# Query and key rotation taken from the raw projection in PSUM, the norms applied later, with a new instruction order

### What does this kernel compute?

```python
h = layernorm(x) * (1 + ca) + sa
x = x + ga * scan_block(h)           # tanh, sigmoid gates, a scan over tokens, layer norm
h = layernorm(x) * (1 + cb) + sb
x = x + gb * ffn(h)                  # two layers of this:

q, k, v = split(shift_token(x) @ wqkv)       # 8 heads of 64
q = q / clip(norm(q), 1e-12) * q_scale
k = k / clip(norm(k), 1e-12) * k_scale
q = q * cos * scale + rotate_half(q) * sin * scale
k = k * cos / scale + rotate_half(k) * sin / scale
attn = softmax(mask(8 * q @ k.T))            # window 64: own and previous window
x = x + (attn @ v) @ wo
x = x + geglu(layernorm(shift_token(x)))     # 128 -> 2 x 341 -> 128
```

### What was edited?

`qk_n` and its step are gone. The cosine and sine products read raw q and k from PSUM, on VectorE only (16 tiles each, of which 6 and 4 were there before); they wait for the square and no longer for the Newton step. The add runs on GpSimd for 10 tiles (5 before). A new step, `k_unit`, multiplies the rotated k by its inverse norm (12 tiles on GpSimd, 4 on VectorE). q's inverse norm is the scale of the exponentials, and a small new VectorE step, `s_bias`, multiplies the negated maximum by it. `qk_u` and `rn` have two buffers, by the unit's parity. The order lists are new on every engine: filler steps fall from 27 to 16 products; copies move from VectorE to ScalarE (v 7 to 2 tiles on VectorE, k 7 to 5, attention output 8 to 4); two table loads are added on ScalarE.

```diff
-        mod_mm.0@0+6 outer_mm.0@1 b_T0.0@0 gate_mm.0@2 b_z.0@1 b_x.0@3 b_T0.1@4 b_dtmm.0@3+1 b_x.1@2 b_T0.2@1
-        b_z.1@0 b_dtmm.1@2 b_x.2@3 b_z.2@0 b_dtmm.2@3 b_mean1.0@3+3 b_var1.0@3+3 b_T0.3@0 b_x.3@3+1 b_z.3@1
-        b_dtmm.3@3+1 b_mean2.0@1 b_mean1.1@0 b_mean1.2@3 b_var2.0@0 b_var1.1@1 b_var1.2@3 b_mean1.3@2
-        b_mean2.1@3+3 q_proj0.0@1 b_mean2.2@3 q_proj1.0@4 b_var2.1@3 v_proj1.0@0 b_var2.2@6 v_proj0.0@3
-        b_var1.3@6 v_proj1.1@6+3 q_proj1.1@0 q_proj0.1@5 q_proj1.2@3 v_proj0.1@2 v_proj1.2@7 v_proj0.2@2
-        kT_mm1.0@0+6 qT_mm1.0@1 kT_mm0.0@5 qT_mm0.0@1 b_mean2.3@0 s_mm1.0@5 s_mm0.0@0 q_proj0.2@5 kT_mm1.1@0
-        qT_mm1.1@1 qT_mm0.1@0 pT_mm11.0@1 pT_mm10.0@0 kT_mm0.1@1 pT_mm01.0@0 pT_mm00.0@1 s_mm1.1@3 oT_mm0.0@1
...
+        mod_mm.0@0+6 outer_mm.0@1 b_T0.0@0 gate_mm.0@2 b_x.0@3 b_z.0@4 b_T0.1@5 b_dtmm.0@3 b_x.1@1 b_z.1@4
+        b_dtmm.1@1 b_mean1.0@1+3 b_var1.0@1+1 b_T0.2@4 b_x.2@1 b_T0.3@0 b_z.2@2 b_mean2.0@3 b_dtmm.2@1
+        b_var2.0@1+1 b_mean1.1@3 b_var1.1@1+3 b_x.3@3 q_proj0.0@4 b_mean2.1@1 b_mean1.2@3 q_proj1.0@6 b_dtmm.3@0
+        b_var2.1@1 b_z.3@3 b_var1.2@2 v_proj0.0@0 qT_mm0.0@2+2 v_proj1.0@0 q_proj1.1@4 b_mean2.2@1 q_proj0.1@6
+        qT_mm1.0@1 kT_mm0.0@2 b_var2.2@4 v_proj1.1@5 s_mm0.0@3 kT_mm1.0@1 v_proj0.1@0 s_mm1.0@1 q_proj0.2@5
+        qT_mm1.1@7 q_proj1.2@3 pT_mm01.0@0 pT_mm00.0@1 kT_mm0.1@2 v_proj0.2@0 v_proj1.2@7 qT_mm0.1@1 pT_mm11.0@2
...
+        b_hB.0 b_scan.2 b_xn1.1 b_x1.1 b_g.2 b_dev1.2 b_dev2.1 rot_u0.0 qk_ss0.0 rot_w0.0 qk_clip0.0 rot0.0
+        rot_u1.0 qk_ss1.0 qk_na0.0 b_x1.2 qk_nb0.0 rot_w1.0 qk_clip1.0 qk_nc0.0 qT0.0 b_dev2.2 rot_u1.1 rot_w1.1
+        qk_na1.0 qk_ss0.1 qk_nb1.0 qk_clip0.1 qk_nc1.0 qk_ss1.1 rot_u0.1 s_max0.0 rot_w0.1 qk_clip1.1 s_bias0.0
+        qk_na0.1 rot0.1 qk_nb0.1 s_max1.0 b_w.3 s_bias1.0 qk_nc0.1 s_rec0.0 b_a.3 s_norm0.0 qk_na1.1 b_scan.3
...
     "gpsimd": """
-        rot_set.0 b_xh.0 b_xh.1 b_xh.2 rot_set.1 b_xh.3 b_xn1.2 b_xn2.1 b_xn1.3 rot_w0.0 rot_u1.0 rot_w1.1
-        rot_u0.1 rot_u1.1 rot0.1 s_norm0.0 rot_w1.2 rot_u1.2 b_xn2.3 rot_u0.2 s_norm1.1 s_norm0.1 c_z.0 rot_w1.3
-        rot_w0.3 rot1.3 rot0.3 s_norm1.2 c_z.1 rot_w1.4 rot_u0.4 rot_u1.4 s_norm0.3 c_z.2 rot_w1.5 rot_u0.5
-        rot_w0.5 s_norm1.4 c_z.3 rot_w1.6 rot_u1.6 rot_w0.6 rot1.6 s_norm0.5 s_norm1.5 rot_w0.7 rot_u0.7
-        rot_w1.7 rot1.7 s_norm0.6 c_z.4 s_norm0.7 c_z.5 c_z.6 c_z.7""",
+        b_xh.0 b_xh.1 rot_set.0 b_xn2.1 b_xh.2 b_xn1.2 rot1.0 k_unit0.0 k_unit1.0 b_xn2.2 rot1.1 s_norm1.0
+        b_xh.3 rot1.2 rot0.2 k_unit1.1 b_xn1.3 s_norm0.1 k_unit1.2 c_z.0 s_norm1.1 k_unit0.3 rot_set.1 s_norm0.3
+        k_unit1.3 rot0.4 c_z.1 k_unit0.4 s_norm1.3 c_z.2 s_norm0.4 rot1.5 rot0.5 c_z.3 k_unit0.5 k_unit1.5
+        rot1.6 rot0.6 s_norm0.5 s_norm1.5 k_unit1.6 rot1.7 c_z.4 s_norm0.6 k_unit0.7 k_unit1.7 c_z.5 c_z.6 c_z.7""",
...
-    "q_proj0": "qk_n0", "q_proj1": "qk_n1", "v_proj0": "v_sb0", "v_proj1": "v_sb1",
+    "q_proj0": "rot_w0", "q_proj1": "rot_w1", "v_proj0": "v_sb0", "v_proj1": "v_sb1",
...
-        rn = sb("rn", [128, TILES, 2 * HEADS])
+        rn = sb("rn", [128, 2, TILES, 2 * HEADS])
         nwt = sb("nwt", [128, TILES, 2 * HEADS])
-        qk_n = sb("qk_n", [128, TILES, 2 * INNER])
-        qk_u = sb("qk_u", [128, TILES, 2 * INNER])
+        qk_u = sb("qk_u", [128, 2, TILES, 2 * INNER])
         qk_w = sb("qk_w", [128, TILES, 2 * INNER])
...
-                pe.wait_ge(sig[f"rot{t}"], u + 1)
+                pe.wait_ge(sig[f"{'rot' if which == 0 else 'k_unit'}{t}"], u + 1)
                 for c in range(PAIRS):
                     o = INNER * which + 128 * c
-                    last = nc.tensor.transpose(pairs(name, u)[:, c, :], qk_u[:, t, o:o + 128], idf[:])
+                    last = nc.tensor.transpose(pairs(name, u)[:, c, :], qk_u[:, u % 2, t, o:o + 128], idf[:])
...
             def norm_exp(u, t):
                 act.wait_ge(sig[f"qk_ln{t}"], u + 1)
-                if u >= 1:
-                    act.wait_ge(sig[f"qk_n{t}"], u)
-                f(rn[:, t, :], lnss[:, t, :], ACT.Exp, scale=-0.5, bias=biases[:, 1:2]).then_inc(sig[f"qk_r{t}"], 1)
+                if u >= 2:
+                    act.wait_ge(sig[f"k_unit{t}"], u - 1)
+                    act.wait_ge(sig[f"s_exp{t}"], u - 1)
+                f(rn[:, u % 2, t, :], lnss[:, t, :], ACT.Exp, scale=-0.5, bias=biases[:, 1:2]).then_inc(sig[f"qk_r{t}"], 1)
...
             def exponentials(u, t):
-                act.wait_ge(sig[f"s_max{t}"], u + 1)
+                act.wait_ge(sig[f"s_bias{t}"], u + 1)
                 if u >= 1:
                     act.wait_ge(sig[f"pT_mm{t}0"], u)
                     act.wait_ge(sig[f"pT_mm{t}1"], u)
                     act.wait_ge(sig[f"s_rec{t}"], u)
                 for h in range(HEADS):
                     o = slice(128 * (h % 4), 128 * (h % 4) + 128)
+                    q_head = 2 * (h % 4) + h // 4
                     last = f(prob[:, t, h, :], ps[:, bank_of[f"s_mm{t}", u] + h // 4, o], ACT.Exp,
-                             bias=nmax[:, t, h:h + 1], accum_out=lsum[:, t, h:h + 1])
+                             bias=ebias[:, t, h:h + 1], scale=rn[:, u % 2, t, q_head:q_head + 1], accum_out=lsum[:, t, h:h + 1])
                 last.then_inc(sig[f"s_exp{t}"], 1)
 
...
-            def normed(u, t):
-                dve.wait_ge(sig[f"qk_newton{t}"], 4 * u + 4)
-                if u >= 1:
-                    dve.wait_ge(sig[f"rot_u{t}"], u)
-                    dve.wait_ge(sig[f"rot_w{t}"], u)
-                v.tensor_tensor(heads(qk_n[:, t, :], 2 * HEADS), two(f"q_proj{t}", u).rearrange("p b (h d) -> p (b h) d", h=HEADS),
-                                rn[:, t, :].unsqueeze(2).broadcast_to([128, 2 * HEADS, DH]),
-                                ALU.mult).then_inc(sig[f"qk_n{t}"], 1)
...
             def rotate_cos(u, t):
-                dve.wait_ge(sig[f"qk_n{t}"], u + 1)
+                dve.wait_ge(sig[f"qk_sq{t}"], u + 1)
                 dve.wait_ge(sig["rot_set"], u // SEQS + 1)
-                if u >= 1:
-                    dve.wait_ge(sig[f"qT_mm{t}"], u)
-                    dve.wait_ge(sig[f"kT_mm{t}"], u)
-                v.tensor_tensor(both(qk_u[:, t, :]), both(qk_n[:, t, :]),
+                if u >= 2:
+                    dve.wait_ge(sig[f"qT_mm{t}"], u - 1)
+                    dve.wait_ge(sig[f"kT_mm{t}"], u - 1)
+                v.tensor_tensor(both(qk_u[:, u % 2, t, :]), two(f"q_proj{t}", u).rearrange("p j (h d) -> p j h d", h=HEADS),
                                 rot[:, u // SEQS, t, 0:2, :].unsqueeze(2).broadcast_to([128, 2, HEADS, DH]), ALU.mult)\
                     .then_inc(sig[f"rot_u{t}"], 1)
 
             def rotate_sin(u, t):
-                dve.wait_ge(sig[f"qk_n{t}"], u + 1)
+
+                dve.wait_ge(sig[f"qk_sq{t}"], u + 1)
                 dve.wait_ge(sig["rot_set"], u // SEQS + 1)
                 if u >= 1:
                     dve.wait_ge(sig[f"rot{t}"], u)
                 for half in range(2):
                     a, b = slice(32 * half, 32 * half + 32), slice(32 - 32 * half, 64 - 32 * half)
-                    last = v.tensor_tensor(both(qk_w[:, t, :])[:, :, :, a], both(qk_n[:, t, :])[:, :, :, b],
+                    last = v.tensor_tensor(both(qk_w[:, t, :])[:, :, :, a],
+                                           two(f"q_proj{t}", u).rearrange("p j (h d) -> p j h d", h=HEADS)[:, :, :, b],
                                            rot[:, u // SEQS, t, 2:4, a].unsqueeze(2).broadcast_to([128, 2, HEADS, 32]), ALU.mult)
                 last.then_inc(sig[f"rot_w{t}"], 1)
 
             def rotate_add(u, t):
                 dve.wait_ge(sig[f"rot_u{t}"], u + 1)
                 dve.wait_ge(sig[f"rot_w{t}"], u + 1)
-                v.tensor_tensor(qk_u[:, t, :], qk_u[:, t, :], qk_w[:, t, :], ALU.add).then_inc(sig[f"rot{t}"], 1)
+                v.tensor_tensor(qk_u[:, u % 2, t, :], qk_u[:, u % 2, t, :], qk_w[:, t, :], ALU.add).then_inc(sig[f"rot{t}"], 1)
+
+            def k_normalise(u, t):
+                dve.wait_ge(sig[f"rot{t}"], u + 1)
+                dve.wait_ge(sig[f"qk_newton{t}"], 4 * u + 4)
+                k = heads(qk_u[:, u % 2, t, INNER:2 * INNER], HEADS)
+                v.tensor_tensor(k, k, rn[:, u % 2, t, HEADS:2 * HEADS].unsqueeze(2).broadcast_to([128, HEADS, DH]), ALU.mult)\
+                    .then_inc(sig[f"k_unit{t}"], 1)
+
+            def score_bias(u, t):
+
+                dve.wait_ge(sig[f"s_max{t}"], u + 1)
+                dve.wait_ge(sig[f"qk_newton{t}"], 4 * u + 4)
+                if u >= 1:
+                    dve.wait_ge(sig[f"s_exp{t}"], u)
+                v.tensor_tensor(ebias[:, t, :].rearrange("p (r c) -> p r c", r=2), nmax[:, t, :].rearrange("p (r c) -> p r c", r=2),
+                                rn[:, u % 2, t, 0:HEADS].rearrange("p (c r) -> p r c", r=2), ALU.mult).then_inc(sig[f"s_bias{t}"], 1)
 
...
-            def rotate_cos(u, t):
-                pool.wait_ge(sig[f"qk_n{t}"], u + 1)
```

(99 more changed lines are left out.)

87 lines of the change are left out of this document (2 added, 85 removed).

### What did one profiled run look like?

How to read it: one execution, slowest core, us unless ns; L and a number is a source line. 1 busy time by engine, 2 the same in 40 slices (tenths; PEclk the granted TensorE clock), 3 DMA queues, 4 the chain that set the end, 5 groups by cost and what they waited for, 6 DMA issues and landing times.

```text
span 240.4 us, 5176 instructions; the slowest of 8 cores (235.1 to 240.4 us)
## 1 busy us (share of the span) xinstructions
PE 211.3 (88%) x1754; PEld 141.5 (59%) x1764; DVE 186.7 (78%) x371; ACT 171.9 (71%) x497; POOL 112.0 (47%) x81
## 2 busy tenths in 40 slices
...
DMA packets 5275, 8.48 MB, mean 35 GB/s; under 512 B 1025, under 2 KB 2946, under 8 KB 5250
## 3 DMA queue, kind: packets, MB, share of 16 engines
...
...
## 4 chain that ended last, share of the span: by engine, by line
PE 63%; ACT 15%; DVE 9%; issue 7%; DMA 3%; SPq 1%; DVEq 0%; ACTq 0%
PE ps L550 9%; PE ps L435 8%; PE ps L482 6%; PE ps L526 5%; PE ps L491 5%; PE ps L561 4%; PE ps L452 4%; ACT prob L712 3%; PE ps L507 3%; DMA x_row<-in_x 3%; PE ps L465 2%; PE ps L442 2%; PE ps L361 2%; PE ps L511 2%; ACT qk_sq L653 2%
## 5 line engine op out<-in xcount | busy, mean ns | idle before, releaser
L712 ACT ACTIVATE prob<-ps,nmax 128x128 f32<-128x128 f32 x128 | 45.0, 390 | 10.0 <-DVE nmax L967 9.8
L1156 POOL TENSOR_TENSOR qk_w<-qk_n,rot 128x512 f32<-128x512 f32 x24 | 33.3, 1410 | 27.5 <-DVE qk_n L952 27.5
L435 PE MATMUL ps<-wq,X 128*128 128x512 f32 x64 | 31.5, 628 | 2.7 <-ACT prob L712 2.7
L712 ACT ACTIVATION_READ_ACCUMULATOR prob<-ps,nmax 128x1 f32 x128 | 29.5, 230 | 0.0
L1167 POOL TENSOR_TENSOR prob<-prob,lrec 128x1024 f32<-128x1024 f32 x10 | 22.8, 2275 | 14.3 <-DVE lrec L974 14.3
L1145 POOL TENSOR_TENSOR qk_u<-qk_n,rot 128x1024 f32<-128x1024 f32 x10 | 25.0, 2505 | 4.2 <-PE ps L452 4.2
L361 PE MATMUL ps<-avg 128*128 128x128 f32 x54 | 12.0, 378 | 13.0 <-DVE qk_n L952 4.7
L653 ACT ACTIVATE qk_sq<-ps 128x1024 f32<-128x1024 f32 x16 | 16.6, 1037 | 9.4 <-PE ps L435 9.4
L967 DVE TENSOR_REDUCE nmax<-ps 128x8 f32<-128x1024 f32 x16 | 19.4, 1217 | 5.0 <-PE ps L482 5.0
L550 PE MATMUL ps<-work,w1s 128*128 128x256 f32 (+1 forms) x96 | 23.2, 386 | 0.0
L452 PE MATMUL ps<-idf,qk_u 128*128 128x128 f32 x128 | 20.0, 294 | 2.9 <-DVE qk_u L1011 0.9
(11 more groups left out here) (128 smaller groups left out, 473.4 us busy)
## 6 DMA issues: line engine op xcount, KB each, us to landing
...
wq<-in_wqkv SPq DMA_DIRECT2D x2, 768.0 KB, 11.2
...
wos<-in_wo SPq DMA_DIRECT2D x1, 512.0 KB, 11.4
...
```

The costliest lines, as they stand in the source:

```text
L435: last = mm(ps[:, bank_of[f"q_proj{t}", u] + j, :], X[:, u % SEQS, TILE * t:TILE * t + TILE], wq[:, u // SEQS, INNER * j:INNER * j + INNER ...
L712: last = f(prob[:, t, h, :], ps[:, bank_of[f"s_mm{t}", u] + h // 4, o], ACT.Exp, bias=nmax[:, t, h:h + 1], accum_out=lsum[:, t, h:h + 1])
L1156: last = g.tensor_tensor(both(qk_w[:, t, :])[:, :, :, a], both(qk_n[:, t, :])[:, :, :, b], rot[:, u // SEQS, t, 2:4, a].unsqueeze(2).broad ...
```

### How long did it take before?

| what | measured |
|---|---|
| time, median of 3 runs | 241.86 us (241.27 to 245.57) |
| the profiled execution | 242.21 us, span 240.4 us on the slowest core |
| TensorE matmul (PE) busy | 211.3 us, 88% |
| VectorE (DVE) busy | 186.7 us, 78% |
| ScalarE (ACT) busy | 171.9 us, 71% |
| GpSimd (POOL) busy | 112.0 us, 47% |
| PE busy, 40 to 60 us, 60 to 80 us | 17.24 us, 14.13 us |
| DVE busy, 140 to 160 us | 19.36 us of 20 |
| DVE normalising (L952) | 16 x 1.220 us = 19.1 us |
| DVE cosine product (L993), add (L1011), copies from PSUM | 1.348 us, 1.436 us, 0.68 us each |
| POOL cosine product (L1145), add (L1163) | 10 x 2.505 us, 5 x 2.901 us |
| filler products (L361) | 54 instructions, 12.0 us |

### What was predicted before the run?

The prediction took TensorE to set the pace once attention runs and to starve before it; idle time (2.8 + 5.9 us), clock loss (about 3.7 us) and some filler were counted as 11 us recovered, giving 231 us, range 222 to 240.

### Did it help?

The kernel now needs 6.6% less time.

The kernel after takes 225.55 us (median of 4, 224.02 to 227.14), before 241.69 us: ratio 0.9338, 95% interval 0.9232 to 0.9444, faster by 16.1 us. The profiled execution took 224.02 us, with a span of 222.2 us (before 242.21 and 240.4). In the two longer executions after (226.87 and 227.14 us) single cores had a mean granted clock of 0.953 and spans of 225.1 to 225.3 us, the others up to 223.1.

The account below looks back on a forecast made before the run.

Parts of the forecast that it names:

- The stage that would pay: Stretch before attention, where TensorE starves; once attention runs, TensorE is 19.64 of 20 us busy and nothing was expected.
- first scores near 53 us, 16 us earlier: Start of attention: first scores from 69.57 to near 53 us, after 5.2 us of VectorE for q's first tile.
- The path: From q and k products to first scores: Newton steps, GpSimd's two 1.41 us sine halves and 2.5 us cosine product leave.
- 11 us recovered: TensorE, mainly 40 to 80 us: idle time, clock loss and some filler together give back 11 us.
- the idle time from 40 to 80 us: TensorE before and at the start of attention: 2.8 + 5.9 us of idle time counted as recoverable.
- the term for fillers: TensorE's filler products: "some" counted within the 11 us recovered, with no size of its own.
- The clock: TensorE from 40 to 80 us: about 3.7 us of clock loss recoverable; clock 0.74 from 60 to 80 us.
- VectorE: forecast 3 to 12 us more: VectorE's work: loses 19.1 normalising, 7.2 adds, about 6 copies; gains 12.2 cosine, 24 sine halves, 8 small products.
- The sine half: Rotation on VectorE: 24 added sine halves, allowed 0.65 to 1.0 us each.
- the strongest way to slower: Attention stage: sine halves stay 1.0 us, VectorE limits, adds 10 us, only 6 return: 246 us; chance of slower 0.08.
- ScalarE: forecast 6 us more: ScalarE's work over the kernel: a gain of about 6 us.
- GpSimd: forecast 29 us less: GpSimd's work over the kernel: a loss of about 29 us.

### Why was the prediction right, and where its steps missed?

The forecast was 231 us (222 to 240) and faster; 225.55 us was measured against 241.69.

**Main cause.** TensorE gets to the attention work 23 us earlier (slowest cores of the two profiles; 20 us by the medians of all cores). The first score product starts at 46.6 us after the change and at 69.9 before, and at 80 us TensorE has 133.69 us of products left and not 150.45: 16.8 of the 18.2 us between the spans. Two parts make it, about equal. The new lists finish the first sequence's scan stage first, so its q and k product starts at 27.6 us and not at 40.1. Then 19.0 us pass to the scores, not 29.8: the rotation and q's transposes no longer wait for the norm (k's still do, through the product with its inverse norm), and the first transposes no longer wait for a bank that a normalising pass of the next unit has to free. Holding the first q and k product back with fillers, in the kernel after, gave 235.4 us (9.8 back); holding back only the scores gave 234.2 us (8.6 back). On the cores at nearly full clock the end moved by as much as the start or the scores did (9.1 for 9.1 us, 8.5 for 8.3). These fillers also take TensorE's time, so the runs show that the early stage has no slack and not that a delay there costs more than elsewhere.

**The stage that would pay was named rightly.** The forecast said that a lighter GpSimd buys nothing once attention runs. TensorE was 19.64 of 20 us busy from 120 to 140 us and is 19.84 now; its idle time after 80 us went from 9.9 to 8.5 us only.

**The step of the sum that was mis-sized: first scores near 53 us, 16 us earlier.** It left the q and k product at 40 us and counted a stretch of 13 us. The start moved by 12.5 us, which the sum did not have, though the new list was in the diff; and the stretch is 18.6 us to the mask product, as a table load on ScalarE, steps of other sequences and a 2.37 us add on GpSimd stand in it. The first error is 12.5 us too little, the second 5.6 us too much, and they cancel in part: 23.3 us earlier in place of 16. So the forecast total owes something to luck.

**The path was read partly wrong.** The forecast took GpSimd's sine halves and cosine product off the path. They were not what came last: the cosine product ended at 56.1 us, and the add that needs it started at 60.45, behind the second unit's sums in VectorE's list. TensorE's last wait, 4.7 us, ended with a normalising pass of the second unit at 61.75 us, which freed the bank for the first transposes; 2.93 us of fillers followed. What of the 10.8 us came from the arithmetic and what from the lists' new order and banks is not shown.

**11 us recovered was too little; 16.1 us came.** The spans of the two profiles differ by 18.2 us. TensorE's idle time fell by about 7.8 us of it, its busy time by 10.4: 5.5 in fillers, of which the forecast counted "some", and 4.9 in other products, such as a scan-stage product (`b_dtmm`) at 571 ns in the mean before and 463 after. Of the idle time from 40 to 80 us, counted at 8.7 us, only 4.1 came back; 2.3 came before 40 us and 1.4 after 80. So the term for fillers and for the stage before 40 us was too small, and the one for idle time too large. The clock came back from 60 to 80 us as counted (0.74 before, 1.00 after), and from 20 to 40 us too (0.83 and 1.00), which was not counted.

**VectorE: forecast 3 to 12 us more, measured 8.4 us less.** The sine half was allowed 0.65 to 1.0 us; it took 0.681 us from PSUM, all 32 between 673 and 692 ns, where it had a mean of 1005 ns from SBUF. The 1005 ns were no cost of the step but waiting: with two SBUF operands the same half took 678 to 1755 ns before, stretched beside GpSimd steps, and up to 2837 ns in a kernel with the old arithmetic in other lists, which came to 252.5 us. The Trainium skill, SBUF — State Buffer, section "Who interferes with whom", says that a VectorE instruction with two SBUF inputs contends with a GpSimd instruction that reads SBUF, and that with at most one SBUF input, outside the two-port modes, it does not. The traces agree: 2837 ns at most with two, 692 ns with one, though GpSimd was at work during ten of the 16 pairs. The sine is only part of the miss: at 0.68 us the forecast's own sum still gives 4 us more. The sine groups grew by 12.8 us (24 halves at 0.65 us would be 15.6), as the eight old halves became shorter too; small products took 5.2 us and not 8, and the adds fell by 8.5 and not 7.2. The groups together fell by about 4 us. The rest of the 8.4 is more overlap of neighbouring steps (their times add up to 15 us more than the busy time before, 20 us after); why was not tested. So the strongest way to slower, sine halves at 1.0 us and VectorE as the limit, did not come about: from 140 to 160 us VectorE was 19.36 of 20 us busy before and 18.27 after.

**ScalarE: forecast 6 us more, measured 14.1 us more.** The term left out is the scale operand of the exponentials: 390 ns became 476 ns, 128 times, 11 us. Without it, with q's inverse norm left out, one takes 393 ns and the kernel 220.53 us: some 5 us of the gain were paid for it. The Trainium skill, ScalarE: Activation LUTs, section "What ACT_TABLE_LOAD costs", gives about 93 ns for each per-partition operand of an activation; here it is 83 ns in the mean (476 less 393) and 90 in the shortest (440 less 350).

**GpSimd: forecast 29 us less, measured 41.7 less.** Its adds and k products took 21.7 us more together (adds 2.37 us each, 2.90 before; k products 1.06 us), its softmax products 5.3 less. TensorE's idle time after 80 us, where most of GpSimd's work stood before, hardly changed (9.9 and 8.5 us).

**Which half did it? Neither alone, with the lists tried.** The old arithmetic with new lists took 252.5 us, and 247.6 with VectorE's two-SBUF steps mostly kept apart from GpSimd's; the new arithmetic with the old TensorE and ScalarE lists took 262.2, and 259.7. In all four the first scores came 29 to 31 us after the first q and k product, as before, and TensorE was idle for 13 to 22 us after 80 us, against 10 before: these lists lose time in the later stage as well, so the runs do not price the halves. In the two with the old arithmetic the first q and k product started at 34.5 and 37.6 us; an early start as after, ahead of which no step of the rotation stands, was not tried with it. Nor were other banks for the first transposes. The lists of after as they stand also cannot be had with the old arithmetic, as one reads from them: the second unit's q and k product takes over banks that the norm pass would have to free, and ScalarE computes that unit's square ahead of the norm's exponential that this pass waits for. That is argued from the lists and was not run. Left open is whether some other list would let the old arithmetic come near 225 us; the two tried do not.
